# Expert results stored in slot order and gathered into the residual by adding transfers

### What does this kernel compute?

```python
def _moe_forward(x, gate_w, w_gate_up, w_down, ws_gate_up, ws_down):
    T = x.shape[0]
    logits = jnp.einsum('th,eh->te', x.astype(jnp.float32), gate_w.astype(jnp.float32))
    scores = jax.nn.softmax(logits, axis=-1)
    topk_w, topk_ids = jax.lax.top_k(scores, TOP_K)          # TOP_K = 6 of 64
    topk_w = topk_w / (jnp.sum(topk_w, axis=-1, keepdims=True) + EPS)
    ...
    gu = jnp.einsum('th,efh->tef', x, w_gate_up)             # 256 -> 2 * 176, each expert
    act = jax.nn.silu(g) * u
    act = act * comb[:, :, None]
    routed = jnp.einsum('tef,ehf->th', act, w_down)
    sgu = jnp.einsum('th,fh->tf', x, ws_gate_up)             # 256 -> 2 * 352, every token
    shared = jnp.einsum('tf,hf->th', jax.nn.silu(sg) * su, ws_down)
    return routed + shared
...
x = x + _L1_ffn_ref(_layernorm(x, axis=-1), ...)
```

### Which lines change?

Three parts. First, `experts` stores each tile's result with one plain transfer (issued by ScalarE) to `sorted_dram`, in slot order. The residual is completed by 6 ranks of 16 indirect transfers on GpSimd, each of which gathers 128 rows and adds them into `x_sb` in the transfer. A rank starts once the tiles up to the last one that it reads are stored (`plan.limit`), and a chunk's transfers wait for the same chunk of the rank before. Second, the late shared experts (chunks 2 and 3) move from `add_parts`, which goes away, to the start of `experts`, ahead of the tile loop; SyncE stores y. Third, what follows: fetches may run 44 tiles ahead instead of 12, the loops on ScalarE and VectorE are unrolled, `route` no longer folds six ranks into a target per slot but accumulates the source rows in one PSUM tile and finds the six limits, and the dense stage `mlp` fills `sorted_dram` (159 x 128 rows of 1 KB) with zeros.

```diff
 def mlp(...):
+            sp.wait_ge(zero_set, 1)
+            sp.dma_start(sorted_dram.rearrange("(n p) d -> p n d", p=P),
+                         zero[:, :].unsqueeze(1).to_broadcast([P, NTILE, D])).then_inc(zero_stored, 16)
+            sp.wait_ge(zero_stored, 16)
...
-FLIGHT = 12
+FLIGHT = 44
+GROUP = 4
+RESULTS = 8
+LANDING = 5
...
 def route(...):
-                    ins = pe.matmul(ps_place(k), at_cell[:, k, i, :], at_tile[:, k, i, :],
-                                    start=i == 0, stop=i == NTT - 1)
-                ins.then_inc(turned_back, 1)
+                    ins = pe.matmul(ps_place, at_cell[:, k, i, :], at_tile[:, k, i, :],
+                                    start=k == 0 and i == 0, stop=k == TOP - 1 and i == NTT - 1)
+                if k == TOP - 1:
+                    ins.then_inc(turned_back, 1)
...
+            dve.tensor_reduce(latest[:, :], tile_f[:, :, 0:TOP].rearrange("p i k -> p k i"), AX_X, ALU.max)\
+                .then_inc(latest_known, 1)
...
-            for k in range(TOP):
-                fold(k)
-
-            dve.tensor_scalar(empty[:, :], place[0][:, :], 0.0, float(NOWHERE), ALU.is_equal, ALU.mult)
-            dve.tensor_scalar(token_i[:, :], place[0][:, :], -1.0, 0.0, ALU.add, ALU.max)
-            dve.drain()
...
+            dve.wait_ge(last_turned, 1)
+            dve.tensor_scalar(plan.limit[:, :], ps_last, 1.0, None, ALU.add)
+            dve.wait_ge(turned_back, 1)
+            dve.tensor_scalar(plan.source[:, :], ps_place, -1.0, 0.0, ALU.add, ALU.max)
...
 def experts(...):
   sync:
+            for c in range(NCH):
+                sp.wait_ge(gathered[c], 16 * CT * TOP)
+                sp.dma_start(y_dram[c].rearrange("(i p) d -> p i d", p=P), x_sb[:, c * CT:(c + 1) * CT, :])\
+                    .then_inc(out_stored, 16)
   tensor, ahead of the loop:
+            for c in range(EARLY, NCH):
+                shared_gate_up(c, 0)
+                if c > EARLY:
+                    shared_down(c - 1)
+                for m in range(1, nm):
+                    shared_gate_up(c, m)
+            for n in range(2):
+                look_up(n)
             pe.wait_ge(pads_set, 1)
+            shared_down(NCH - 1)
             for n in range(-2, NTILE + 1):
...
   scalar:
+            def store(n):
+                if not exists(n):
+                    return
+                act.wait_ge(y_copied, n + 1)
+                act.dma_start(sorted_dram[n * P:(n + 1) * P, :], y[n % LY][:, :]).then_inc(y_stored[n % LY], 16)
+
+            def place(n):
+                if not exists(n):
+                    return
+                act.wait_ge(y_stored[n % LY], 16 * (n // LY + 1))
+                act.sem_inc(placed, 1)
+
+            for n in range(N_LATE):
+                shared_gate(n)
+            for n in range(-2, NTILE + 2 + LANDING):
+                copy_x(n + 2)
+                gate(n + 1)
+                store(n - 2)
+                place(n - 2 - LANDING)
...
   gpsimd:
-            def put(n):
-                pool.wait_ge(y_copied, n + 1)
-                pool.indirect_dma_start(out=parts_dram[:, :],
-                                        out_offset=bass.IndirectOffsetOnAxis(ap=target[:, n:n + 1], axis=0),
-                                        in_=y[n % L][:, :], in_offset=None, bounds_check=last_row,
-                                        oob_is_err=False)\
-                    .then_inc(y_placed[n % L], 16)
+            def gather(i, k, before):
+                if i % CT == 0:
+                    wait(pool, gathered[i // CT], 16 * CT * before)
+                pool.indirect_dma_start(out=x_sb[:, i, :], out_offset=None, in_=sorted_dram[:, :],
+                                        in_offset=bass.IndirectOffsetOnAxis(ap=plan.slots[:, i, k:k + 1], axis=0),
+                                        compute_op=ALU.add).then_inc(gathered[i // CT], 16)
+
+            for n in range(NTILE):
                 fetch(n)
-            for n in range(NTILE):
-                fetch(n + L - 1)
-                put(n)
+            pool.wait_ge(late_added, NCH - EARLY)
+            pool.wait_ge(early_added, EARLY)
+            for before, k in enumerate(reversed(range(TOP))):
+                pool.wait_ge(placed, pool.value_load(plan.limit[0:1, k:k + 1], min_val=1, max_val=NTILE))
+                pool.sem_inc(rank_placed, 1)
+                pool.wait_ge(rank_placed, before + 1)
+                for i in range(NTT):
+                    gather(i, k, before)
-
-def add_parts(nc, tag, x_sb, parts_dram, y_dram, shared):
...
```

More of the change, by code:

```diff
@@ L1007, with mlp @@
 NORM_AT = NM - 6
-def mlp(nc, tag, x_sb, ident, xn, decoder, n_decoded):
+def mlp(nc, tag, x_sb, ident, xn, decoder, n_decoded, sorted_dram):
     turn_at = {NORM_AT + 1: 0, NORM_AT + 2: 1}
@@ L1019, in mlp @@
         gs = s.sbuf("gs", [P, 2, CHUNK])
+        zero = s.sbuf("zero", [P, D])
+        zero_set = s.sem("zero_set")
+        zero_stored = s.sem("zero_stored")
         inner = s.sbuf("inner", [P, RING, CHUNK])
@@ L1059, in _ @@
                 decoder.load(sp, n)
+            sp.wait_ge(zero_set, 1)
+            sp.dma_start(sorted_dram.rearrange("(n p) d -> p n d", p=P),
+                         zero[:, :].unsqueeze(1).to_broadcast([P, NTILE, D])).then_inc(zero_stored, 16)
+            sp.wait_ge(zero_stored, 16)
         @block.gpsimd
         def _(pool):
+            pool.memset(zero[:, :], 0.0).then_inc(zero_set, 1)
             for n in range(n_decoded, decoder.n):
@@ L1245, in __init__, with route @@
         self.end = s.sbuf("end", [P, NE], I32)
-def route(nc, tag, x_sb, rows, ident, ident_bf, gate_w, ws_gate_up, ws_down, rows_dram, plan, source, target, shared):
+        self.source = s.sbuf("source", [P, NTILE], U32)
+        self.slots = s.sbuf("slots", [P, NTT, 8], U32)
+        self.limit = s.sbuf("limit", [1, TOP], I32)
+def route(nc, tag, x_sb, rows, ident, ident_bf, gate_w, ws_gate_up, ws_down, rows_dram, plan, shared):
     xn_all = rows[:, :, 0:D]
@@ L1296, in route @@
         at_cell = s.sbuf("at_cell", [P, TOP, NTT, P], F16)
[L1297 to L1300, removed]
+        latest = s.sbuf("latest", [P, TOP])
+        last = s.sbuf("last", [TOP, 1])
         ps_a = s.psum("ps_a", [P, 2, S])
@@ L1341, in route @@
         turned_back = s.sem("turned_back")
+        latest_known = s.sem("latest_known")
+        last_known = s.sem("last_known")
+        last_turned = s.sem("last_turned")
         block = ctx.enter_context(nc.Block())
@@ L1346, in on_pool @@
             return k % 2 == 0
-        def ps_place(k):
-            return ps_a[:, k // 3, (k % 3) * NTILE:(k % 3 + 1) * NTILE]
+        ps_place = ps_a[:, 0, 0:NTILE]
+        ps_latest = ps_a[0:TOP, 1, D:D + P]
+        ps_last = ps_a[0:1, 1, D + P:D + P + TOP]
         @block.sync
@@ L1525, in turn_back, with turn_latest, turn_last @@
                 for i in range(NTT):
-                    ins = pe.matmul(ps_place(k), at_cell[:, k, i, :], at_tile[:, k, i, :],
-                                    start=i == 0, stop=i == NTT - 1)
-                ins.then_inc(turned_back, 1)
+                    ins = pe.matmul(ps_place, at_cell[:, k, i, :], at_tile[:, k, i, :],
+                                    start=k == 0 and i == 0, stop=k == TOP - 1 and i == NTT - 1)
+                if k == TOP - 1:
+                    ins.then_inc(turned_back, 1)
+            def turn_latest():
+                pe.wait_ge(latest_known, 1)
+                pe.transpose(ps_latest, latest[:, :], ident[:, :])
+            def turn_last():
+                pe.wait_ge(last_known, 1)
+                pe.transpose(ps_last, last[:, :], ident[0:TOP, 0:TOP]).then_inc(last_turned, 1)
             turn(0)
@@ L1547, in _ @@
             gate_up(1, 2)
+            turn_latest()
             turn_owner()
@@ L1551, in _ @@
                 turn_back(k)
+                if k == TOP - 2:
+                    turn_last()
         @block.vector
@@ L1636, in _ @@
             dve.tensor_copy(cell_f[:, :, :], cell_i[:, :, :])
+            dve.tensor_copy(plan.slots[:, :, 0:TOP], slot_i[:, :, 0:TOP])
             mul(1, 0)
@@ L1654, in _, with experts @@
             mark_cells(3)
+            dve.tensor_reduce(last[:, :], ps_latest, AX_X, ALU.max).then_inc(last_known, 1)
             mark_cells(4)
             mark_cells(5)
-            for k in range(TOP):
-                fold(k)
-            dve.tensor_scalar(empty[:, :], place[0][:, :], 0.0, float(NOWHERE), ALU.is_equal, ALU.mult)
-            dve.tensor_scalar(token_i[:, :], place[0][:, :], -1.0, 0.0, ALU.add, ALU.max)
[L1662 to L1668, removed]
+            dve.wait_ge(last_turned, 1)
+            dve.tensor_scalar(plan.limit[:, :], ps_last, 1.0, None, ALU.add)
+            dve.wait_ge(turned_back, 1)
+            dve.tensor_scalar(plan.source[:, :], ps_place, -1.0, 0.0, ALU.add, ALU.max)
+def experts(nc, tag, ident, w1, w2, rows_dram, sorted_dram, y_dram, plan, x_sb, shared):
     R = PLACES
@@ L1672, in experts @@
```

(237 more changed lines are left out.)

125 lines of the change are left out of this document (7 added, 118 removed).

### What does the profiler show before the change?

The page is one execution under the profiler, slowest core; times in us unless marked ns, Lnnn a source line. Parts: engine busy times, 40 slices in busy tenths (PEclk is TensorE's granted clock), DMA queues, the critical chain, the costliest instruction groups (busy, mean ns, idle before and its releaser), DMA issues. The chain is left out here.

```text
span 1401.0 us, 21357 instructions
## 1 busy us (share of the span) xinstructions
PE 1256.7 (90%) x6241; PEld 881.2 (63%) x6241; DVE 765.6 (55%) x2026; ACT 451.1 (32%) x889; POOL 493.8 (35%) x594
## 2 busy tenths in 40 slices
PE   5879998988899999969799979669999999999975
PEld 3555555656688888856455546447777777777743
DVE  6668877833534343356445535835555555555556
ACT  1215544545533333223234422712222222222210
POOL 7003332324200000020300000957777777777720
PEclk9969999999999999989899989879999999999988
DMA  7798665501000000016643202076677666643257
GB/s 273 224 209 130 98 94 77 85 10 43 18 1 0 1 0 1 1 38 240 194 120 100 73 1 90 19 221 216 200 211 215 202 191 205 211 130 84 49 157 263
DMA packets 107295, 164.51 MB, mean 117 GB/s; under 512 B 24295, under 2 KB 56923, under 8 KB 107200
## 3 DMA queue, kind: packets, MB, share of 16 engines
q1 hardware_dynamic: 89824, 122.49, 33.2%
q0 software_dynamic: 15264, 38.69, 9.6%
q10 hardware_dynamic: 2112, 2.10, 0.4%
HBM read 122.43 MB, written 48.69 MB: 122 GB/s over the span
## 5 line engine op out<-in xcount | busy, mean ns | idle before, releaser
L1788 PE MATMUL experts_ps_gu<-experts_wgu,experts_xt 128*128 x636 | 226.0, 478 | 2.2 <-ACT experts_xt L1834 2.2
L921 DVE TENSOR_REDUCE att_mx<-att_ps 128x1 f32<-128x512 f32 (+3 forms) x240 | 151.8, 652 | 89.1 <-PE att_ps L721 53.3
L721 PE MATMUL att_ps<-stacks_ks,stacks_qs 96*128 96x512 f32 (+4 forms) x384 | 156.7, 476 | 29.7 <-PEq L165 16.2
L1917 POOL DMA_INDIRECT y_parts<-experts_y,moe_target x159 | 163.1, 1026 | 56.7 <-issue 37.5
L1911 POOL DMA_INDIRECT experts_x<-x_rows,moe_source x159 | 155.1, 976 | 58.3 <-issue 47.4
L1834 ACT ACTIVATE experts_xt<-experts_ps_x 128x256 f32<-128x256 f32 x159 | 60.9, 383 | 332.4 <-PE experts_ps_x L1777 326.5
L857 ACT ACTIVATE att_pt<-att_ps 128x1024 f32<-128x1024 f32 (+3 forms) x160 | 121.7, 764 | 133.8 <-PE att_ps L743 133.3
L1808 PE MATMUL experts_ps_y<-experts_wd,experts_ht 96*128 x636 | 163.7, 379 | 0.9 <-DVE experts_ht L1865 0.9
L1788 PEld LDWEIGHTS experts_ps_gu<-experts_wgu,experts_xt 128*128 128x128 f32 x636 | 108.2, 190 | 68.4 <-issue 34.9
L1865 DVE COPY experts_ht<-experts_ps_h 96x256 f32<-96x256 f32 x159 | 66.9, 421 | 119.4 <-PE experts_ps_h L1798 119.2
L721 PEld LDWEIGHTS att_ps<-stacks_ks,stacks_qs 96*128 96x128 f32 (+1 forms) x384 | 80.1, 213 | 81.8 <-issue 43.3
(11 more groups left out here) (224 smaller groups left out, 2225.3 us busy)
## 6 DMA issues: line engine op xcount, KB each, us to landing
experts_wgu<-L_ffn_w_gate_up SPq DMA_DIRECT2D x64, 352.0 KB, 3.4
stacks_qs<-q_parts SPq DMA_DIRECT2D x112, 128.0 KB, 3.2
stacks_ks<-k_parts SPq DMA_DIRECT2D x112, 128.0 KB, 3.4
experts_wd<-L_ffn_w_down SPq DMA_DIRECT2D x64, 192.0 KB, 4.0
combine_got<-y_parts SPq DMA_DIRECT2D x24, 512.0 KB, 8.8
v<-stacks_values SPq DMA_DIRECT2D x4, 1024.0 KB, 6.6
stacks_vs<-v SPq DMA_DIRECT2D x16, 256.0 KB, 6.0
dense_words<-codes SPq DMA_DIRECT2D x3, 1024.0 KB, 10.7
```

The lines of the kernel that those rows point to most:

```text
L721: ins = pe.matmul(out, qs[a][z][0:rows_a, h, i * P:(i + 1) * P], ks[a][z][0:rows_a, h, 0:width(i)], start=a == 0, stop=a == last_part and ...
L921: dve.tensor_reduce(mx[:, hs[0]:hs[-1] + 1, i], ps_1[:, (u.n * ng + g) % 2, 0:len(hs) * width(i)] .rearrange("p (h w) -> p h w", h=len(hs) ...
L1788: ins = pe.matmul(ps_gu[:, u.bank, 0:2 * FE], xt[:, u.bank, k, :], at_place(wgu, u, k), start=k == 0, stop=k == KD - 1)
L1917: pool.indirect_dma_start(out=parts_dram[:, :], out_offset=bass.IndirectOffsetOnAxis(ap=target[:, n:n + 1], axis=0), in_=y[n % L][:, :], i ...
```

### What were the times without the change?

| | |
|---|---|
| time, median of three runs | 1403.08 us |
| profiled execution, span | 1401.0 us |
| TensorE matmul busy | 1256.7 us (90%) |
| VectorE busy | 765.6 us (55%) |
| ScalarE busy | 451.1 us (32%) |
| GpSimd busy | 493.8 us (35%) |
| `experts`: indirect fetches | 159, mean 976 ns |
| `experts`: indirect scatters | 159, mean 1026 ns |
| `experts`: gate and up multiplies | 636, 226.0 us busy |

### What was predicted before the run?

TensorE was taken to bound the expert loop, ending at 1362; 96 gathers on GpSimd's queue run to 1366, then landing and store. With 21 us given and 42 us of tail taken, it predicted 1380 us, range 1366 to 1420.

### Did it help?

The kernel now needs 2.0% more time.

| | before | after |
|---|---|---|
| time, median | 1403.05 us | 1433.7 us (1427.82 to 1436.03) |
| profiled execution, span | 1401.0 us | 1433.5 us |

The ratio after to before is 1.0203 with a 95% interval of 1.0177 to 1.0229: the change made the kernel slower by about 2%, 31 us, and the interval does not say on which side of 2%. The 1506.06 us in the range of before is one slow execution and is left out of the ratio.

The account below looks back on a forecast made before the run.

Parts of the forecast that it names:

- I price a gather like a fetch, 0.95 + 0.30 us: GpSimd's queue: each adding gather costs what a fetch does, some 1.28 us with the waits, 123 us to 1366.
- the gathers stand in GpSimd's queue behind the last fetch and set the end: GpSimd's queue: the 96 gathers wait behind 159 fetches, the last needing tile 114 turned, about 1241, and run to 1366.
- 14 us from the last issue to the end: After the gathers end at 1366: landing, 4 us, and the last store of y, 6 us, lead to 1376 to 1380.
- The rival that came true: Gathers: adding in the transfer slows each to 1.9 us, kernel at 1436, slower by 2.3%; slower by over 2% got 0.20.
- The loop is bound by TensorE: Expert loop: matrix multiplies fill 90.10 of 91.00 us in a late stretch, 2.6 us a tile; the change leaves this work.
- The late shared experts ahead of the loop cost 24 us: Before the expert loop: the shared experts take 35 us there, less 11 us TensorE waited for the first rows anyway.
- an exchange for time at the end: Whole sum: 21 us given by the loop's later start, 42 us taken from the 60 us tail behind the loop.
- Dropping the fold saves 4 us: Between the last routing multiplies, 914.26, and the plan's last write, 918.82: folding shrinks to one operation, 4 us less.
- The zero fill costs nothing: Filling with zeros ahead of the expert block lies in a stage whose transfers idle, so it costs nothing.
- The ranks are ready in time: Gathers behind the fetches: the ranks should be stored in time, since transfers fall to 63 GB/s after 1250.
- empty tiles at the end of the loop: Late loop: the fall to 63 GB/s after 1250 was read as empty tiles whose scatter writes nothing.
- the time from there to the end, which the forecast put at 18 us: Tail behind the loop: the loop ends at 1362, gathers at 1366, and landing and last store lead to 1376 to 1380.

### Why was the prediction wrong?

The main cause of the measured outcome is the price of an adding gather on GpSimd's queue. The 96 indirect transfers that add into the residual take 1.55 us of GpSimd each plus a gap of 0.30, 178 us in a row (1248.5 to 1426.4), and for the last 58 us nothing else works. With the addition alone taken out of these transfers, an issue took 0.95 us and the kernel 1380.38 us, 0.9816 of the kernel before in place of 1.0203. With the addition kept and rows of half the bytes, the issue stayed at 1.55 us and the kernel took 1430.83 us, so it isn't the amount of data that holds GpSimd back.

Point by point:

- **The step that failed: "I price a gather like a fetch, 0.95 + 0.30 us", 1.28 us with the waits and 123 us for the 96.** The price came from a row of the kernel before, a fetch of rows by an indirect transfer, which is a plain copy. The adding transfer is the same instruction with an operation, and it cost 1.55 + 0.30 us. That the gathers stand in GpSimd's queue behind the last fetch and set the end was right; the term was mis-sized: 178 us for 123, 55 us more.
- **How the rest of that sum came out.** With the term corrected, the forecast of 1380 becomes 1435, and 1433.7 was measured, but the closeness is partly luck. The forecast allowed 14 us from the last issue to the end, where 7.1 were measured, and the profiled run was 6.0 us late before the changed part began (below); the two nearly cancel.
- **The rival that came true.** A gather of 1.9 us in all, gap included, which leads to 1436 us, had been named as the strongest way to the other side; 1.85 us was measured. It got a chance of 0.20, and the range of 1366 to 1420 left it out. No trace of the kernel before held a transfer that adds, so the 1.28 us was a guess on the one term that filled the end of the sum, and the range had to reach at least to the named rival.
- **The Trainium skill, "Perfetto Trace Analysis", section "DMA Instruction — SWDGE (GPSIMD)",** says that the reported span of such an instruction ends when its descriptors have been written, not when the data have moved. The traces agree in that the span ends before the landing: an issue of 1.55 us stood beside landings of 3.7 us and more, and halving the bytes changed the landing (median 3.8 to 3.3 us) but not the issue. What GpSimd does in the added 0.60 us no run shows.
- **The loop is bound by TensorE: right.** After the change it is busy for 60.00 of 60 us in the late loop, and the stores on ScalarE's queue and the deeper fetching left its length as it was: from the first to the last gate-and-up multiply it is 408.9 us before and after.
- **The late shared experts ahead of the loop cost 24 us: right.** From the block's first weight transfer to the loop's first multiply it is 33.4 us in place of 8.4, so 25.0. It was too quickly booked as an exchange for time at the end, though: this work delays the queue of gathers as much as the loop. With it moved behind the loop, beside the gathers, the kernel took 1416.03 us, 18 us less, and was still slower than before (1.0074). The gathers came forward by only 13.8 us of the 25: without that work TensorE waited 12.94 us for the first rows, and its granted clock stood at 0.50 (1.2 GHz) during the first three tiles, where the kernel after has 1.00 (2.4 GHz).
- **Dropping the fold saves 4 us: right.** From the dense stage's first gating multiply to the block's first weight transfer it is 591.8 us in place of 595.7.
- **The zero fill costs nothing: right.** It landed 63.1 us after its issue at 366.1, and the stage around it spans 284.7 us from its first to its last gating multiply, 284.6 before.
- **The ranks are ready in time: right, but only because the gathers were slow.** No gather waited for one. With the addition taken out, so that a gather cost the 0.95 + 0.30 us of the forecast, the second rank waited 5.4 us. The reason that the forecast gave, empty tiles at the end of the loop, no run tests.
- **Not foreseen: 6.0 us ahead of all that.** The dense stage of the profiled run began at 329.4 and not at 323.4, after a first attention whose code is the same. In both kernels TensorE's granted clock was 1.00 (2.4 GHz) from 60 to 70 us, with TensorE busy for 6.49 and 6.43 of these 10 us, and 0.50 (1.2 GHz) from 80 us on; it was back at 1.00 by 100 us in the kernel before and by 105 in the kernel after. Whether the clock made the delay or followed from it is open. In the three kernels of the experiments, with the same code there, the stage began at 323.3 to 324.8, so the 6.0 us are not an effect of the change. Without them the two spans lie 26.5 us apart and not 32.5, and the fastest execution of the kernel after, 1427.82 us, lies 24.8 us above the median before; how many executions had this delay isn't known.

The balance of the profiled runs: the loop ends 25.6 us later (6.0 of the run, -3.9 of the fold, the rest the shared experts), and the time from there to the end, which the forecast put at 18 us, is 65.9, against 59.0 before. What the change took from the end, the shared experts, 24 loads with their adds and a barrier, came back there as gathers, and the shared experts at the front came on top.

### What carries over to other kernels?

An addition in the transfer isn't free merely because no arithmetic engine does it: here it raised the issue of 128 rows on GpSimd's serial queue from 0.95 to 1.55 us, and 96 of them outlasted all that they replaced. Price a queue by its own instruction, count how many issues are left when the producer ends, and ask what delays the first of them; where an instruction of that form isn't in any trace yet, give it a range and not the price of its nearest kin. Work for an idle engine belongs beside such a queue, not ahead of it; but expect less back than the work took at the front (here 13.8 us of 25), if the engine then starts from a wait.

### What did the hardware show?

The adding gather's issue time did not depend on the bytes: 1550 ns with rows of 1 KB and of 512 bytes. Its packets differ too. GpSimd's transfer queue in the kernel after, in the one with plain gathers and in the one with half rows (queue: packets, MB, share of 16 engines):

```profile
q0 software_dynamic: 21456, 38.65, 13.9%
```

```profile
q0 software_dynamic: 12240, 38.65, 10.8%
```

```profile
q0 software_dynamic: 21456, 32.36, 11.2%
```

The plain kernel's 255 indirect transfers (159 fetches and 96 gathers) make 12240 packets, 48 each; with 48 for each fetch (the 318 fetches and scatters of the kernel before make 15264, 48 each too), an adding gather makes (21456 - 159 x 48) / 96 = 144, at either row size. So 128 rows travel in three times as many packets when they are added, and the issue takes 1.6 times as long. Whether the packets cause the longer issue was not tried.
